# Two small self attentions: scores contracted over 32 or 64 rows, keys masked for four heads, the TensorE loop written out

### What does this kernel compute?

```python
# fourth block ("gqa"): 16 heads of 8 channels, four groups of queries share one key/value head
Q = (x @ Wq + bq).reshape(B, L, 4, 4, 8); K = (x @ Wk + bk).reshape(B, L, 4, 8); V = (x @ Wv + bv).reshape(B, L, 4, 8)
attn = softmax(einsum('bqkgd,blkd->bkgql', Q, K) / sqrt(8), axis=-1)
out  = einsum('bkgql,blkd->bqkgd', attn, V).reshape(B, L, D) @ Wo + bo
# sixth block ("mha"): 8 heads of 16 channels, on a layer-normed input
q, k, v = (xn @ W.T + b for W, b in (q, k, v))
attn = softmax(q @ k.T * 128 ** -0.5, axis=-1)      # per batch and head, 100 x 100
out  = (attn @ v) @ o_w.T + o_b + x
```

### Which lines change?

The scores no longer contract all 128 channels. Four heads have 32 channels in `gqa` and 64 in `mha`; each product takes the rows of its four heads from the query tile and the key tile, and the mask repeats every 32 or 64 rows, so one set of four masked copies serves all heads. VectorE makes two of them and ScalarE two. The second round's copies in `gqa` are gone. The products read queries and values straight from QF and VA; the DMAs to QB and VB, their buffers and their semaphores are gone. TensorE's loop over batches is a Python loop, so that every address is a constant; the loops of the other engines stay. The order of TensorE's work in a step is the same.

```diff
-        KB_DVE = 5
+        KB_DVE, KB_HEADS = 2, 4
...
-                self.KB = f32(B * heads * L).rearrange("p (b n) -> p b n", b=B)
+                self.KB = f32(B * KB_HEADS * L).rearrange("p (b n) -> p b n", b=B)
+                self.group_rows = KB_HEADS * 128 // heads
...
-                self.QB = [f32(L) for _ in range(2)]
-                self.VB = [f32(256) for _ in range(2)]
...
-            def scores(b, par, r, i, qpar, qcount):
-                nc.tensor.wait_ge(s[f"qb_loaded{qpar}"], qcount)
+            def scores(b, par, r, i):
                 nc.tensor.wait_ge(s["subtracted"], q.before("subtracted") + i + 1)
                 for j in range(2):
-                    m = nc.tensor.matmul(PS[0:L, 2 * par + j, 0:HT], q.QB[qpar], q.KB[:, b, bass.ds((8 * r + 4 * j) * L, 4 * L)] if isinstance(b, int)
-                                         else q.KB_FLAT[:, bass.ds(b * (q.heads * L) + (8 * r + 4 * j) * L, 4 * L)], start=True, stop=True)
+                    at = (2 * r + j) * q.group_rows
+                    m = nc.tensor.matmul(PS[0:L, 2 * par + j, 0:HT], q.QF[at:at + q.group_rows, b * L:(b + 1) * L], q.KB[at:at + q.group_rows, b, :], start=True, stop=True)
                 m.then_inc(s["s_mm"], 1)
...
-                nc.tensor.wait_ge(s["kb_dve"], q.before("kb_dve") + (r + 1) * KB_DVE)
-                nc.tensor.wait_ge(s["kb_act"], q.before("kb_act") + (r + 1) * (8 - KB_DVE))
-                scores(b, i, r, i, b, q.before(f"qb_loaded{b}") + 16)
+                nc.tensor.wait_ge(s["kb_dve"], q.before("kb_dve") + KB_DVE)
+                nc.tensor.wait_ge(s["kb_act"], q.before("kb_act") + KB_HEADS - KB_DVE)
+                scores(b, i, r, i)
...
-            def body(b, u, more):
+            for b in range(B):
                 for r in range(q.R):
...
-                        m = nc.tensor.matmul(PS[32 * j:32 * j + 32, 6, c * w:(c + 1) * w], q.VB[u][0:L, at:at + 32], q.PT[par][0:L, g * w:(g + 1) * w],
+                        m = nc.tensor.matmul(PS[32 * j:32 * j + 32, 6, c * w:(c + 1) * w], q.VA_FLAT[0:L, b * 256 + at:b * 256 + at + 32], q.PT[par][0:L, g * w:(g + 1) * w],
                                              start=(c == 0), stop=True, skip_group_check=True)
...
-            steps_small(nc.tensor, q, body)
...
-            def block_keys(r):
-                for h in range(8 * r, 8 * r + KB_DVE):
+            def block_keys():
+                for h in range(KB_DVE):
                     nc.vector.tensor_scalar(q.KB[:, :, h * L:(h + 1) * L], by_batch(q.KF), q.mask[:, h:h + 1], None, ALU.mult).then_inc(s["kb_dve"], 1)
...
             for i in range(2):
-                if i == 1 and q.R == 2:
-                    block_keys(1)
                 maxima(i, i)
                 subtract(i, i)
...
-            for r in range(q.R):
-                for h in range(8 * r + KB_DVE, 8 * r + 8):
+            for h in range(KB_DVE, KB_HEADS):
...
-        def sp_small(q):
...
-    o["of_head8"] = np.repeat(np.eye(8, dtype=f), 16, axis=0)
+    o["of_group"] = np.concatenate([np.tile(np.repeat(np.eye(4, dtype=f), n, axis=0), (32 // n, 1)) for n in (8, 16)], axis=1)
```

More of the change, by code:

```diff
@@ L1055, in pe_fourier @@
                 nc.tensor.matmul(PS[:, 4 + j, 0:HT], MIX, half(X[0], j), start=True, stop=True).then_inc(op_done, 1)
-        KB_DVE = 5
+        KB_DVE, KB_HEADS = 2, 4
         SMALL_SEMS = {s: sem("small_" + s) for s in (
-            "qk_mm", "v_mm", "q_ready", "k_ready", "va_zero", "va_one", "v_ready", "kb_dve", "kb_act", "qb_loaded0", "qb_loaded1",
-            "vb_loaded0", "vb_loaded1", "s_mm", "max_ready", "subtracted", "exp_done", "t_mm", "pt_ready", "pv_done", "as_ready",
+            "qk_mm", "v_mm", "q_ready", "k_ready", "va_zero", "va_one", "v_ready", "kb_dve", "kb_act", "s_mm", "max_ready", "subtracted", "exp_done", "t_mm", "pt_ready", "pv_done", "as_ready",
             "den_mm", "ln_done", "rd_ready", "acc_ready")}
@@ L1085, in __init__ @@
                 self.at_x = 6 if first is None else 10
-                self.mask = wts["of_head"] if heads == 16 else wts["of_head8"]
+                self.mask = wts["of_group"][:, 0:4] if heads == 16 else wts["of_group"][:, 4:8]
             def before(self, name):
@@ L1095, in before @@
                 if name in ("kb_dve", "kb_act"):
-                    return self.first.R * (KB_DVE if name == "kb_dve" else 8 - KB_DVE)
-                return 16 * B // 2 if "loaded" in name else B * self.first.R
+                    return KB_DVE if name == "kb_dve" else KB_HEADS - KB_DVE
+                return B * self.first.R
         def scores_view(v):
@@ L1139, in pe_small @@
                 b, r = i // q.R, i % q.R
-                nc.tensor.wait_ge(s["kb_dve"], q.before("kb_dve") + (r + 1) * KB_DVE)
-                nc.tensor.wait_ge(s["kb_act"], q.before("kb_act") + (r + 1) * (8 - KB_DVE))
-                scores(b, i, r, i, b, q.before(f"qb_loaded{b}") + 16)
+                nc.tensor.wait_ge(s["kb_dve"], q.before("kb_dve") + KB_DVE)
+                nc.tensor.wait_ge(s["kb_act"], q.before("kb_act") + KB_HEADS - KB_DVE)
+                scores(b, i, r, i)
                 if i == 0:
                     nc.tensor.wait_ge(s["v_ready"], q.before("v_ready") + 2)
+                    nc.tensor.wait_ge(s["va_zero"], q.before("va_zero") + 1)
+                    nc.tensor.wait_ge(s["va_one"], q.before("va_one") + 1)
                     transposes(0, 0)
-            def body(b, u, more):
+            for b in range(B):
                 for r in range(q.R):
[L1149 to L1154, removed]
+                    i, par = b * q.R + r, (b * q.R + r) % 2
+                    if i + 2 < B * q.R:
+                        scores((i + 2) // q.R, par, r, i + 2)
                     nc.tensor.wait_ge(s["pt_ready"], q.before("pt_ready") + i + 2)
@@ L1161, in body @@
                         at = (4 * r + g) * 32
-                        m = nc.tensor.matmul(PS[32 * j:32 * j + 32, 6, c * w:(c + 1) * w], q.VB[u][0:L, at:at + 32], q.PT[par][0:L, g * w:(g + 1) * w],
+                        m = nc.tensor.matmul(PS[32 * j:32 * j + 32, 6, c * w:(c + 1) * w], q.VA_FLAT[0:L, b * 256 + at:b * 256 + at + 32], q.PT[par][0:L, g * w:(g + 1) * w],
                                              start=(c == 0), stop=True, skip_group_check=True)
                     m.then_inc(s["pv_done"], 1)
-                    if not isinstance(i, int) or i < B * q.R - 1:
+                    if i < B * q.R - 1:
                         transposes(i + 1, 1 - par)
@@ L1182, in dve_small @@
             nc.vector.tensor_scalar(two(q.QF), PS[:, 0:2, 0:HT], wts[q.w + "bq"][:, 0:1], q.scale, ALU.add, ALU.mult).then_inc(s["q_ready"], 1)
-            def block_keys(r):
-                for h in range(8 * r, 8 * r + KB_DVE):
+            def block_keys():
+                for h in range(KB_DVE):
                     nc.vector.tensor_scalar(q.KB[:, :, h * L:(h + 1) * L], by_batch(q.KF), q.mask[:, h:h + 1], None, ALU.mult).then_inc(s["kb_dve"], 1)
             nc.vector.wait_ge(s["k_ready"], q.before("k_ready") + 1)
-            block_keys(0)
+            block_keys()
             bias = wts[q.w + "bv"][0:L, :].rearrange("p (g n) -> p g n", g=8)
@@ L1226, in act_small @@
             nc.scalar.wait_ge(s["k_ready"], q.before("k_ready") + 1)
-            for r in range(q.R):
-                for h in range(8 * r + KB_DVE, 8 * r + 8):
-                    nc.scalar.activation(q.KB[:, :, h * L:(h + 1) * L], by_batch(q.KF), ACT.Copy, scale=q.mask[:, h:h + 1]).then_inc(s["kb_act"], 1)
+            for h in range(KB_DVE, KB_HEADS):
+                nc.scalar.activation(q.KB[:, :, h * L:(h + 1) * L], by_batch(q.KF), ACT.Copy, scale=q.mask[:, h:h + 1]).then_inc(s["kb_act"], 1)
             if q.R == 2:
@@ L1615, in build @@
         for q in (gqa, mha):
-            q.KB_FLAT = q.KB.rearrange("p b n -> p (b n)")
             q.VA_FLAT = q.VA.rearrange("p b g n -> p (b g n)")
@@ L1671, in _ @@
                 sp.dma_start(W5[n][0:64], a[n]).then_inc(w5_ld, 16)
-            sp_small(gqa)
             sp_xattn5()
-            sp_small(mha)
             for j in range(2):
@@ L1751 @@
     "eps": ("mamba", (128, 1)), "one": ("mamba", (128, 1)), "sel32": ("mamba", (128, 32)),
-    "of_head": ("mamba", (128, 16)), "of_head8": ("mamba", (128, 8)), "w_in": ("first", (128, 512)), "conv_w": ("mamba", (128, 16)), "conv_b": ("mamba", (128, 4)), "w_xp": ("arena", (128, 2, 2, 128)),
+    "of_head": ("mamba", (128, 16)), "of_group": ("mamba", (128, 8)), "w_in": ("first", (128, 512)), "conv_w": ("mamba", (128, 16)), "conv_b": ("mamba", (128, 4)), "w_xp": ("arena", (128, 2, 2, 128)),
     "w_dt": ("arena", (128, 2, 256)), "dt_b": ("mamba", (128, 4)), "a_log": ("mamba", (128, 64)), "d_skip": ("mamba", (128, 4)),
```

### What did one profiled run look like?

One profiled execution on the slowest core, in us unless ns is written; L12 is line 12 of the kernel. 1 busy time (PEld: TensorE's weight loads), 2 busy tenths in 40 slices (PEclk: granted clock), 3 DMA queues, 4 the chain that ended last, 5 costly groups with the idle time before them and its releaser, 6 DMA issues.

```text
span 1125.2 us, 17911 instructions
## 1 busy us (share of the span) xinstructions
PE 951.3 (85%) x5466; PEld 545.4 (48%) x5502; DVE 725.3 (64%) x1115; ACT 566.8 (50%) x1109; POOL 491.2 (44%) x336
## 2 busy tenths in 40 slices
PE   6676676675899799799998698899999999999776
PEld 3332332331444444444444444477677777766344
DVE  3689989969667467467640554476786687673252
ACT  3445444443476466566675567345345434443244
POOL 2596766625433224224100112056777576757001
PEclk9799999996899899899999999689999999999998
DMA  2364534306479448457450300110011000000010
GB/s 63 112 227 165 206 128 146 103 1 122 96 85 151 106 49 146 97 63 136 87 54 1 101 19 15 53 54 27 27 53 50 29 26 26 27 1 0 1 32 27
DMA packets 47941, 81.88 MB, mean 73 GB/s; under 512 B 13553, under 2 KB 27345, under 8 KB 47746
## 3 DMA queue, kind: packets, MB, share of 16 engines
q1 hardware_dynamic: 46722, 75.48, 29.8%
q10 hardware_dynamic: 1152, 5.50, 1.6%
HBM read 68.43 MB, written 10.00 MB: 70 GB/s over the span
## 4 chain that ended last, share of the span: by engine, by line
PE 57%; ACT 7%; DVE 7%; issue 6%; POOL 2%; ACTq 0%; another core or an unknown queue 0%; POOLq 0%; DVEq 0%
PE ps L1402 10%; PE ps L1425 9%; PE ps L741 8%; PE ps L759 7%; PE ps L706 4%; PE ps L1369 4%; DVE arena L926 3%; PE ps L682 2%; PE ps L795 2%; PE ps L1134 2%; PE ps L675 2%; ACT arena L1236 2%; PE ps L1382 1%; POOL arena L1514 1%; PE ps L1443 1%
## 5 line engine op out<-in xcount | busy, mean ns | idle before, releaser
L1514 POOL TENSOR_TENSOR arena<-arena 128x800 f32<-128x800 f32 x96 | 185.0, 1927 | 113.1 <-ACT arena L1486 112.3
L827 ACT ACTIVATE arena<-ps 128x400 f32<-128x400 f32 (+1 forms) x384 | 172.4, 504 | 81.0 <-PE ps L759 78.4
L905 DVE TENSOR_REDUCE arena<-ps 128x1 f32<-128x512 f32 (+3 forms) x273 | 168.0, 653 | 55.5 <-PE ps L706 26.8
L1486 ACT ACTIVATE arena<-arena 128x400 f32<-128x400 f32 x192 | 101.0, 536 | 133.6 <-DVE arena L1544 133.3
L1544 DVE TENSOR_TENSOR arena<-ps,arena 128x400 f32<-128x400 f32 x192 | 106.4, 568 | 88.4 <-PE ps L1425 88.3
L1402 PE MATMUL ps<-arena 128*128 128x400 f32 (+1 forms) x384 | 150.6, 501 | 0.3 <-issue 0.3
L453 POOL TENSOR_TENSOR arena<-arena 128x800 f32<-128x800 f32 x63 | 118.8, 1891 | 50.6 <-DVE arena L552 44.2
L759 PE MATMUL ps<-arena 97*128 97x200 bf16 (+1 forms) x768 | 124.4, 254 | 18.4 <-issue 12.9
L552 DVE TENSOR_TENSOR_SCAN arena<-ps,arena 128x400 f32<-128x400 f32 x128 | 119.6, 977 | 20.5 <-ACT ps L382 10.3
L706 PE MATMUL ps<-arena 128*128 128x512 bf16 (+3 forms) x276 | 107.4, 398 | 16.7 <-DVE arena L926 13.6
L382 ACT ACTIVATE ps<-arena 128x396 f32<-128x396 f32 x128 | 75.2, 594 | 89.9 <-DVE arena L552 84.0
(11 more groups left out here) (206 smaller groups left out, 1405.6 us busy)
## 6 DMA issues: line engine op xcount, KB each, us to landing
arena<-b_rows SPq DMA_DIRECT2D x64, 400.0 KB, 3.5
arena<-k_parts SPq DMA_DIRECT2D x48, 361.0 KB, 13.2
k_parts<-arena SPq DMA_DIRECT2D x8, 1083.0 KB, 5.3
ctxT<-ctx_t SPq DMA_DIRECT2D x10, 722.0 KB, 4.1
arena<-ctx SPq DMA_DIRECT2D x8, 704.0 KB
ctxT<-ctx_t ACTq DMA_DIRECT2D x6, 722.0 KB, 4.8
weights_late<-pack_late SPq DMA_DIRECT2D x1, 1737.5 KB, 8.5
arena<-arena SPq DMA_DIRECT2D x16, 100.0 KB
```

The lines of the kernel that those rows point to most:

```text
L827: nc.scalar.activation(PT[kt % 2][0:n, g * HT:(g + 1) * HT], PS[0:n, unit % 3, 0:HT], ACT.Exp).then_inc(exp_done, 1)
L905: nc.vector.tensor_reduce(MX[0:m, t, c:c + 1], PS[0:m, 3 + unit % 2, 0:KC[c][1]], X_AXIS, ALU.max).then_inc(mx_read, 1)
L1514: nc.gpsimd.tensor_tensor(DS[0:n, :], PT5[kt % 2][0:n, :], (ZERO if kt == 0 else DS)[0:n, :], ALU.add).then_inc(ds5, 1)
```

### How fast was the old version?

| what | value |
|---|---|
| median of 3 executions | 1132.33 us (1129.38 to 1133.64) |
| the profiled execution: its time, its span | 1127.0 us, 1125.2 us |
| mean granted TensorE clock in it | 0.946 of full speed |
| busy: TensorE, VectorE, ScalarE, GpSimd | 951.3, 725.3, 566.8, 491.2 us |
| weight loads of TensorE (overlap its products) | 545.4 us |
| chain that ended last, by engine | TensorE 57%, ScalarE 7%, VectorE 7%, issue 6% |
| first and last transposes of L1134 (start) | 643.9 us, 1106.6 us |

### Did it help?

Slower: a run takes 1.6% more time than it did.

| | before | after |
|---|---|---|
| median | 1132.99 us (1129.38 to 1135.04, 4 executions) | 1151.04 us (1149.87 to 1151.61, 4 executions) |
| profiled execution: time, span | 1127.0 us, 1125.2 us | 1149.87 us, 1148.1 us |
| mean granted TensorE clock in it | 0.946 | 0.907 |
| busy: TensorE, VectorE, ScalarE | 951.3, 725.3, 566.8 us | 981.0, 718.7, 562.6 us |

The ratio is 1.0161, 95% interval [1.0134, 1.0189]: the change costs 18 us, 1.6%. VectorE and ScalarE have less to do, as the diff says; TensorE is busy 30 us longer, although its score products contract fewer rows.

What follows compares the result with a forecast made beforehand. The prediction took a 3.22 us loop through ScalarE's exponentials to bound the steps, unchanged by the change. Setup gains of 2.2 + 0.7 in gqa and 0.9 in mha sum to 3.8 us: 1128.5 us, range 1122 to 1133.

Steps and rivals of the forecast that it cites:

- the loop through ScalarE: Steady steps of both attentions: transposes, copy out of PSUM, logarithm, two exponentials, next transposes; repeats every 3.22 us.
- The change shortens nothing in this loop, so I give nothing for the 24 steps.: Steady steps of both attentions: no gain, even if the two score products overlap and their 1.51 us shrinks.
- the scores lie outside the loop: Steady steps of both attentions: scores run in TensorE's remaining time, outside the 3.22 us cycle.
- its strongest way to a slower kernel: Both attentions: overlapped scores idle TensorE, its clock falls, transposes go from 0.89 to about 1.8 us; 1148 us, chance 0.09.
- the first scores 1.2 us earlier: gqa setup: 3.12 us of five VectorE copies give way to about 1.9 us of ScalarE's two.
- the scores of step 1 2.2 us earlier: gqa setup: without the second round's 2.74 us of copies, these scores start at about 643.5 instead of 645.74.
- 0.7 us back from the clock: gqa setup: step 1's scores took 3.00 us against 1.51; a shorter gap returns about half of the 1.5 us.
- the 0.9 forecast: mha setup: key copies fall from 2.8 us to 1.9 us, a gain of 0.9 us.
- the query and value DMAs: Both attentions: these DMAs were ahead of their users, so removing them gives nothing.
- the forecast of 3.8 us: Whole kernel: total gain from both setups, 2.2 + 0.7 + 0.9 us, or 0.34%.

### Why was the prediction wrong?

**The main cause.** The changed kernel takes 18 us more (1151.04 against 1132.99 us, ratio 1.0161) because gqa's steps run at TensorE's lower clock level: granted clock 0.50, 1.2 GHz, over all of 60 us where it was 1.00, 2.4 GHz, before. TensorE's four groups of products in a step add up to 1.50 + 0.71 + 1.59 + 0.83 = 4.63 us at that level, more than the 3.22 us of the loop through ScalarE that set the pace before. From the transposes of step 1 to those of step 15, 13 intervals of 4.63 us and a last one of 3.81 make 64.0 us, 18.6 more than the 45.4 before. Two things are needed for it. The clock is lost in gqa's setup, where TensorE waits about 3 us for maximum, subtraction and exponential; the kernel before loses it there too (0.57 at 644 to 650 us). And the changed products, with scores over 32 rows, do not bring it back, where four full-row score products in the old setup did: they ran 5.66 us at 0.50, and the clock was 1.00 again from 652 us on.

**How it was shown.** With nothing changed in the steps, but TensorE kept busy in the setup by nine full-row products, the kernel took 1129.08 us (median of 10) and gqa's steps stayed at 1.00. With a single burst of five such products before the scores of step 9, the steps took 4.64 us before the burst and 3.2 to 3.3 after it (one execution). With the scores contracted over all 128 rows, so that they add up all groups of heads, and all else as changed, it took 1127.19 us. With one full-row product more in each step it took 1134.84 us, and the clock came back in the first steps. With both 32-row products in the same rows, which gives the second one the wrong heads and 2.91 us to the pair instead of 1.59, the clock stayed at 0.50 for 75 us and the kernel took 1165.9 us: duration alone does not lift it.

**The step that failed.** "The change shortens nothing in this loop, so I give nothing for the 24 steps." The durations in that loop were read from steps at full clock and carried over as constants. That the scores lie outside the loop was true only while TensorE had time left, and it had little: at full clock its records fill 38.84 of 42 us in these steps. At half clock it is the bound. The sign of the whole result hangs on this step, and the range of 1122 to 1133 us with it.

**The rival that was named.** The prediction gave as its strongest way to a slower kernel that overlapped scores leave TensorE idle in every step, so that the clock falls, at 1148 us. The level and the time were close, the mechanism was not: idle time in the steps does not drop the clock (steps busy 34.99 of 45 us held 1.00), and the slowdown lies in gqa alone, at 1.4 us in each of 13 steps, not in 22 steps of both attentions at 0.9 us. It got a chance of 0.09. The profile before already showed the clock lost in the setup: two score products of 3.00 us together against 1.51. The prediction read these as time that a shorter wait might give back; the question that it left out was what brings the clock back, and whether the change takes that away.

**The setup of gqa: the right sum from wrong terms.** The prediction had the first scores 1.2 us earlier and the scores of step 1 2.2 us earlier, as fewer key copies stood before them, and 0.7 us back from the clock: 2.9 together. With full-row scores and all else as changed, where the setup kept the full clock, the transposes of step 1 came 3.0 us earlier, counted from x ready (17.9 us against 20.95). But the first scores came only 0.5 us earlier (6.7 against 7.2) and the scores of step 1 only 1.3 (12.3 against 13.6); these then took 1.36 us instead of 3.00, 1.6 from the clock. That the sum fits is luck. What the prediction missed is that TensorE held the first scores almost as long as the copies did. In the kernel before it was at its other setup products until 638.86 us and stood idle for only 0.48 us before the scores (the bracket); in the changed kernel the chain of waits runs from these products straight into the scores:

```profile
639.34 1.56 PE L1126 MATMUL ps<-arena 128*100 128x400 f32 x4 [0.48 <-DVE arena L1185]
```

In the changed kernel itself the transposes of step 1 come 2.4 us earlier, with part of the setup at the lower clock.

**The setup of mha was right only in its copies.** The 2.8 us of copies fell to 1.8 us, and the first scores came 0.8 us earlier where all before them took the same time (the kernel with nine full-row products in gqa's setup), near the 0.9 forecast. But the clock, 1.00 from mha's first scores to its last steps in the one profile before, fell to 0.50 after the first scores in the profile of the changed kernel and in six profiles of its variants. In the changed kernel the part from the first scores to the end of the output product takes 2.1 us more for it. Its mha stretch is still 0.3 us shorter than before, as the first scores came 2.5 us earlier: 0.9 of that is the change, and 1.6 is that the two projections ahead of the copies happened to run at full clock (2.97 us against 4.59). In these six mha took 51.9 to 53.2 us, against 50.4 before. Full-row scores did not prevent it (52.9 us). This term, too, took the clock for granted; why mha's setup keeps the clock in one profile and loses it in others stays open.

**The rest.** That the query and value DMAs and the loop's form are worth nothing was not tried by itself. The kernel with full-row scores gains 6 us over before (ratio 0.995 [0.9926, 0.9974], so 3 to 8 us), the one with nine full-row products in gqa's setup 2.4 us (0.9983 [0.9961, 1.0005]); the forecast of 3.8 us lies between, and neither run separates the terms.

### What carries over to other kernels?

Before TensorE work off the critical path is made smaller, look at the granted clock in the stretches around it: where it dips in a setup and recovers in the steps, the "spare" work may be what recovers it, and every product takes longer if it does not (here 1.50 us against 0.91 for the transposes, 0.71 against 0.36 for the denominators). Price such a change twice, once with durations of the full clock and once with those of the lower one, and check which engine is then the bound. If the small products are wanted, a few full-row products where TensorE waits in the setup can keep the clock: nine of them took this kernel from 1151.04 to 1129.08 us. One burst of five inside the loop raised it too; a burst at the loop's start was not tried.

### What did the runs show of the hardware?

In these steps the clock kept the level that it had. The same sequence of steps kept the granted clock at 0.50 for 60 us and at 1.00 for 45 us, depending on the level at which it was entered, and in one execution a burst of five full-row products (3.99 us) moved it from the first to the second, 1.1 us after the burst began.

TensorE busy in the record is not enough to raise the clock: 60.00 of 60 us at 0.50 with 32-row scores, and 75.00 of 75 us with 32-row scores twice as long. It rose with full-row products in the kernel before, with one more of them in a step, and in the burst. In mha, whose scores use 64 rows, the clock of the changed kernel was 0.56 at 1100 to 1106 us and 0.95 over the steps from 1111 to 1130 us, and with nine products in gqa's setup mha was at 0.50 from about 1078 to 1095 us and then at 1.00: there the clock did come back. How the chip weighs rows against time, and why in one kernel (full-row scores) the setup lost no clock in the profiled execution, stays open.

The Trainium skill, "TensorE: Matmul & The Clock Gate", Part 1 (The HAM clock gate), says that the gate has two states, that the slow one is the default and that activity releases it. The traces agree on the two levels, 0.50 and 1.00. The same section has sustained busy time end the slow state; here the measurement differs and decides, with 60 us of unbroken TensorE records at 0.50.

Two products on different groups of 32 rows do run side by side at full clock: the pair took 0.87 us in the changed kernel, and 1.53 us with both in the same rows. The Trainium skill, "TensorEngine Tiling (Array Packing)", Tiling Modes, Key Properties, says that different tiles can execute in parallel; the trace agrees. What it saved, 0.7 us of TensorE time in a step at full clock, was not on the path.
